# Four fused graph layers on one core: one score burst per attention layer, double v, E-transpose and output buffers, and a new order on four engines

### What is the reference?

```python
def L0(x):                 # max over nodes
    A = einsum('od,bdn->bon', adj, x); C = A + b[None, :, None]
    pre = A[:, :, None, :] + (C - A)[:, :, :, None]
    return max(relu(pre), axis=-1)
def L1(x):                 # neighbours, then weights
    return einsum('bnd,do->bno', einsum('nm,bmd->bnd', adj, x), weight) + bias
def L2(x):                 # attention "a": 8 heads of 32, mask where adj == 0
    q, k, v = split(x @ w_qkv)
    attn = softmax(where(adj == 0, -inf, q @ k.T * scale))
    o = (attn @ v) @ w_proj + b_proj
    return o + (layernorm(o) * ln_gamma + ln_beta)
def L3(x):                 # attention "c": additive mask
    q, k, v = x @ Wq + bq, x @ Wk + bk, x @ Wv + bv
    attn = softmax(q @ k.T / sqrt(32) + (1 - adj) * -1e9)
    return (attn @ v) @ Wo + bo
x = _layernorm(x + L0(x)); x = _layernorm(x + L1(x))
x = _layernorm(x + L2(x)); x = _layernorm(x + L3(x))
```

### What was edited?

- The scores of both items of a layer (16 heads) are one burst of 32 matmuls under one wait for the four S banks, where they were two bursts of 16 at different places of the turn.
- `pT` and `oT` exist once per layer, and `v` twice per layer. v of layer a moves one turn later.
- The values products of both layers stand in one stretch, a and c in alternation, and the output projections follow each other.
- The order of pieces in the turn is new on TensorE, ScalarE, VectorE and GpSimd, and so is the allotment of PSUM banks. The neighbours product of L1 is issued at the end of the turn before. The store lags by 8 turns.
- The weights are staged in tiles of their own and not in the attention tiles; the common wait for all constants is replaced by one wait ahead of each weight's first use. Ten turns precede the hardware loop, where it was eight.

```diff
-LAG = {"L0": 0, "L1": 1, "a": 2, "a_tail": 3, "a_out": 4, "c": 5, "c_tail": 6}
-LAST_LAG = 7
+PERIOD = 2
+HEAD = 10
+LAST_LAG = 8
 S_BANKS = (2, 3, 4, 5)
-USES = [
-    ("xT_c", "c", (0,)), ("yT", "L1", (1,)), ("S_a1", "a_tail", S_BANKS), ("pv_c", "c_tail", (1,)),
-    ("q_c", "c", (0,)), ("k_c", "c", (3,)), ("proj_c", "c_tail", (2,)), ("h1", "L1", (4,)),
-    ("v_c", "c", (1,)), ("S_c0", "c", S_BANKS), ("xT_a", "a", (1,)), ("A0", "L0", (0,)),
-    ("S_c1", "c", S_BANKS), ("q_a", "a", (1,)), ("pv_a", "a_tail", (0,)), ("k_a", "a", (2,)),
-    ("proj_a", "a_tail", (5,)), ("v_a", "a", (0,)), ("S_a0", "a", S_BANKS),
-]
-TURNS = [
-    ("c", 0, 1), ("c", 0, 0), ("c", 1, 1), ("c", 1, 0),
-    ("a", 0, 0), ("a", 0, 1), ("a", 1, 0), ("a", 1, 1),
-]
-ORDER = [u for u, _, _ in USES]
-NAMES = [u for u in ORDER if u[:2] != "S_"]
+COPIES = {"oT": 2, "pT": 2, "v": 2}
+BANK = {
+    "yT": 0, "xT_c": 1, "q_c": 1, "k_c": 2, "proj_c": 0, "v_c": 0,
+    "h1": 1, "A0": 3, "xT_a": 4, "q_a": 4, "k_a": 3, "proj_a": 2,
+    "v_a": 0, "pv_c": 1, "pv_a": 0,
+}
+NAMES = list(BANK)
...
+        pT = by_layer("pT", lambda at: [[sb(f"pT_sb{at}{u}{b}", [P, 4, N]) for b in range(PAIR)] for u in range(UNITS)])
+        oT = by_layer("oT", lambda at: halves(f"oT{at}", [P, PAIR, DC, N]))
+        SPLIT = {"xT_a": xT["a"], "xT_c": xT["c"], "yT": yT, "pv_a": [oT["a"]], "pv_c": [oT["c"]]}
...
-            for i in range(PERIOD * HEAD_TURNS):
-                body(i, i)
-            with eng.Fori(HEAD_TURNS, GROUPS // PERIOD) as turn:
+        def absent(num):
+            return not 0 <= num < GROUPS
+        def engine_program(eng, body, left=None):
+            for rep in range(HEAD):
+                body(lambda lag: (rep - lag, rep - lag))
+            with eng.Fori(HEAD // PERIOD, GROUPS // PERIOD) as turn:
                 for p in range(PERIOD):
-                    body(turn * PERIOD + p, PERIOD * HEAD_TURNS + p)
-            for i in range(GROUPS, GROUPS + LAST_LAG):
-                body(i, i)
+                    body(lambda lag: (turn * PERIOD + (p - lag), HEAD + p - lag))
+            if left:
+                left()
+            for rep in range(GROUPS, GROUPS + LAST_LAG + 1):
+                body(lambda lag: (rep - lag, rep - lag))
...
+            def scores(L, g, num):
+                if absent(num):
+                    return
+                pe.wait_ge(drained[f"q_{L}"], g + 1)
+                pe.wait_ge(drained[f"k_{L}"], g + 1)
+                wait_bank(pe, f"S_{L}", g, num)
+                for u in range(UNITS):
+                    for c in range(DC):
+                        for r in range(4):
+                            rows = slice(32 * r, 32 * r + 32)
+                            n = (u * DC + c) * N
+                            last = pe.matmul(S[r][:, n:n + N], of(qT[L], num)[rows, c, u * N:(u + 1) * N],
+                                             of(kT[L], num)[rows, c, u * N:(u + 1) * N], start=True, stop=True)
                 last.then_inc(s_done[L], 1)
-            def turn(L, u, b, i, rep):
-                stage = f"{L}_tail"
-                if not runs(stage, rep):
-                    return
-                g = i - LAG[stage]
...
-            def body(i, rep):
-                if rep == LAG["L1"]:
-                    pe.wait_ge(s_wsplit, 1)
-                if rep == LAG["a"]:
-                    pe.wait_ge(s_wsplit, 2)
+            def body(at):
+                rep = at(0)[1]
+                if rep == 2:
                     bias_through_projection()
-                if rep == LAG["a_tail"]:
-                    pe.wait_ge(s_ready, 1)
-                transpose_input("c", i, rep)
-                turn("c", 0, 1, i, rep)
-                turn("c", 0, 0, i, rep)
-                l1_neighbours(i, rep)
-                turn("c", 1, 1, i, rep)
-                turn("c", 1, 0, i, rep)
-                scores("a", 1, "a_tail", i, rep)
-                values("c", 0, 0, i, rep)
-                values("c", 0, 1, i, rep)
-                values("c", 1, 0, i, rep)
-                values("c", 1, 1, i, rep)
-                queries("c", i, rep)
-                keys("c", i, rep)
-                project_out("c", i, rep)
-                l1_weight(i, rep)
-                project_v("c", i, rep)
-                scores("c", 0, "c", i, rep)
-                turn("a", 0, 0, i, rep)
-                transpose_input("a", i, rep)
-                turn("a", 0, 1, i, rep)
-                l0_product(i, rep)
-                turn("a", 1, 0, i, rep)
-                scores("c", 1, "c", i, rep)
-                turn("a", 1, 1, i, rep)
-                queries("a", i, rep)
-                values("a", 0, 0, i, rep)
-                values("a", 0, 1, i, rep)
-                values("a", 1, 0, i, rep)
-                values("a", 1, 1, i, rep)
-                keys("a", i, rep)
-                project_out("a", i, rep)
-                project_v("a", i, rep)
-                scores("a", 0, "a", i, rep)
-            engine_program(pe, body)
+                turn("c", 0, 0, *at(6))
+                turn("c", 0, 1, *at(6))
+                queries("c", *at(5))
+                project_v("a", *at(3))
+                l0_product(*at(0))
+                transpose_input("a", *at(2))
+                keys("c", *at(5))
+                l1_weight(*at(1))
+                turn("c", 1, 0, *at(6))
+                turn("c", 1, 1, *at(6))
+                scores("c", *at(5))
+                turn("a", 0, 0, *at(3))
+                turn("a", 0, 1, *at(3))
+                project_v("c", *at(5))
+                turn("a", 1, 1, *at(3))
+                turn("a", 1, 0, *at(3))
+                values("a", 0, 0, *at(3))
+                values("a", 0, 1, *at(3))
+                values("c", 0, 0, *at(6))
+                values("c", 0, 1, *at(6))
+                values("a", 1, 0, *at(3))
+                values("a", 1, 1, *at(3))
+                values("c", 1, 0, *at(6))
+                values("c", 1, 1, *at(6))
+                keys("a", *at(2))
+                queries("a", *at(2))
+                project_out("a", *at(3))
+                project_out("c", *at(6))
+                transpose_input("c", *at(4))
+                scores("a", *at(2))
+                l1_neighbours(*at(0))
+            engine_program(pe, body, loop_left)
...
+            def body(at):
+                rep = at(0)[1]
                 if rep == 1:
-                    split_weights(3, N_WEIGHTS)
+                    split_weights(1, 2)
+                if rep == 2:
+                    split_weights(2, 5)
+                if rep == 3:
+                    split_weights(5, N_WEIGHTS)
+                drain_pT("c", 0, 1, *at(6))
+                exps("a", 0, 0, *at(3))
+                drain_q("c", *at(5))
+                exps("a", 0, 1, *at(3))
+                exps("a", 1, 0, *at(3))
+                upper_half("xT_a", *at(2))
+                exps("a", 1, 1, *at(3))
+                drain_pT("c", 1, 0, *at(6))
+                drain_pT("c", 1, 1, *at(6))
+                drain_v("a", *at(3))
+                drain_pT("a", 0, 1, *at(3))
+                drain_pT("a", 0, 0, *at(3))
+                l0_relu(*at(0))
+                drain_v("c", *at(5))
+                drain_pT("a", 1, 1, *at(3))
+                drain_pT("a", 1, 0, *at(3))
+                exps("c", 0, 0, *at(5))
+                upper_half("pv_a", *at(3))
+                upper_half("pv_c", *at(6))
+                exps("c", 0, 1, *at(5))
+                l0_out(*at(0))
+                drain_q("a", *at(2))
+                exps("c", 1, 0, *at(5))
+                upper_half("xT_c", *at(4))
+                exps("c", 1, 1, *at(5))
+                upper_half("yT", *at(0))
+                drain_pT("c", 0, 0, *at(5))
...
+            def body(at):
+                rep = at(0)[1]
+                lower_half("yT", *at(1))
+                mask("a", 1, *at(3))
+                l2_scale(*at(4))
+                invert("c", 1, *at(6))
+                l0_statistics(*at(0))
+                invert("a", 0, *at(3))
+                l0_max(*at(0))
+                drain_k("c", *at(5))
+                lower_half("xT_a", *at(2))
+                l1_residual(*at(1))
+                l2_sum(*at(4))
+                invert("a", 1, *at(3))
+                l1_statistics(*at(1))
+                l3_statistics(*at(7))
+                mask("c", 0, *at(5))
+                mask("c", 1, *at(5))
+                outer_statistics(*at(4))
+                lower_half("pv_a", *at(3))
+                lower_half("pv_c", *at(6))
+                l2_out(*at(4))
+                l3_out(*at(7))
+                drain_k("a", *at(2))
+                l1_out(*at(1))
+                invert("c", 0, *at(5))
+                l2_bias(*at(3))
+                inner_statistics(*at(3))
+                l3_residual(*at(6))
+                lower_half("xT_c", *at(4))
+                mask("a", 0, *at(2))
                 if rep == 0:
```

(215 more changed lines are left out.)

438 lines of the change are left out of this document (163 added, 275 removed).

### Where does the old version spend its time?

One profiled execution on the slowest core, in us unless ns is written; L12 is line 12 of the kernel. 1 busy time (PEld: TensorE's weight loads), 2 busy tenths in 40 slices (PEclk: granted clock), 3 DMA queues, 4 the chain that ended last, 5 costly groups with the idle time before them and its releaser, 6 DMA issues.

```text
span 1714.2 us, 57474 instructions
## 1 busy us (share of the span) xinstructions
PE 1629.8 (95%) x18309; PEld 1435.0 (84%) x18309; DVE 1474.7 (86%) x7635; ACT 1453.7 (85%) x5448; POOL 1128.6 (66%) x1350
## 2 busy tenths in 40 slices
PE   5899999999999999999999999999999999999975
PEld 4688888888888888888888888888888888888864
DVE  5688899898899899889889889989889989988863
ACT  3698988988988988888888898898898898888864
POOL 2567667667667667766766766766766766776552
PEclk9899999999999999999999999999999999999986
DMA  3000000000000000000000000000000000000000
GB/s 103 14 9 26 26 18 18 24 18 18 24 21 15 24 24 12 24 24 12 24 24 12 24 24 18 18 24 18 18 24 22 15 24 24 12 24 13 8 14 19
DMA packets 38636, 37.20 MB, mean 22 GB/s; under 512 B 3264, under 2 KB 38336, under 8 KB 38592
## 3 DMA queue, kind: packets, MB, share of 16 engines
q1 hardware_dynamic: 38592, 36.65, 6.9%
HBM read 19.86 MB, written 16.78 MB: 21 GB/s over the span
## 4 chain that ended last, share of the span: by engine, by line
PE 24%; POOL 24%; issue 20%; ACT 17%; DVE 12%; POOLq 1%; SPq 1%; DMA 0%; DVEq 0%; ACTq 0%
POOL E_c_sb L975 11%; ACT E_c_sb L600 10%; PE S L384 6%; ACT pT_sb L613 4%; PE PT L430 4%; PE GB L370 4%; PE S L370 3%; DVE nt_c_sb L770 3%; PE GB L384 3%; PE S L410 3%; PE GB L448 2%; POOL rstd_nc L992 2%; POOL x1b L980 2%; POOL x2b L980 2%; POOL ox L1046 2%
## 5 line engine op out<-in xcount | busy, mean ns | idle before, releaser
L600 ACT ACTIVATE E_c_sb<-nt_c_sb,nmax_c 128x128 f32<-128x128 f32 x1024 | 397.3, 396 | 4.0 <-DVE nmax_c L770 4.0
L600 ACT ACTIVATE E_a_sb<-nt_a_sb,nmax_a 128x128 f32<-128x128 f32 x1024 | 397.6, 400 | 1.2 <-DVE nmax_a L770 1.2
L975 POOL TENSOR_TENSOR E_c_sb<-E_c_sb,rinv_c 128x1024 f32<-128x1024 f32 x128 | 242.9, 1898 | 219.0 <-DVE rinv_c L781 219.0
L613 ACT COPY pT_sb<-PT 128x512 f32<-128x512 f32 x512 | 287.8, 589 | 72.6 <-PE PT L430 72.5
L975 POOL TENSOR_TENSOR E_a_sb<-E_a_sb,rinv_a 128x1024 f32<-128x1024 f32 x128 | 242.9, 1897 | 91.2 <-DVE rinv_a L781 91.2
L770 DVE CUSTOM_DVE_ANT_0 nt_c_sb<-S,bias_c 128x128 f32<-128x128 f32 x1024 | 226.0, 286 | 9.4 <-issue 8.1
L770 DVE CUSTOM_DVE_ANT_0 nt_a_sb<-S,bias_a 128x128 f32<-128x128 f32 x1024 | 226.1, 287 | 6.8 <-issue 3.6
L600 ACT ACTIVATION_READ_ACCUMULATOR E_a_sb<-nt_a_sb,nmax_a 128x1 f32 x1024 | 203.2, 198 | 0.0
L600 ACT ACTIVATION_READ_ACCUMULATOR E_c_sb<-nt_c_sb,nmax_c 128x1 f32 x1024 | 199.0, 194 | 0.0
L430 PE MATMUL PT<-ident,E_a_sb 128*128 128x128 f32 x1024 | 165.4, 285 | 3.5 <-POOL E_a_sb L975 3.5
L430 PEld LDWEIGHTS PT<-ident,E_a_sb 128*128 128x128 f32 x1024 | 112.0, 142 | 64.2 <-POOL E_a_sb L975 48.7
(11 more groups left out here) (148 smaller groups left out, 5184.2 us busy)
## 6 DMA issues: line engine op xcount, KB each, us to landing
x<-in_x_dram SPq DMA_DIRECT2D x64, 256.0 KB, 2.7
out_dram<-out_sb SPq DMA_DIRECT2D x64, 256.0 KB, 2.2
nt_a_sb<-in_L_gnn_w_qkv_dram SPq DMA_DIRECT2D x1, 768.0 KB, 6.3
nt_c_sb<-in_L_gnn_weight_dram SPq DMA_DIRECT2D x1, 256.0 KB, 3.1
nt_c_sb<-in_L_gnn_w_proj_dram SPq DMA_DIRECT2D x1, 256.0 KB, 6.8
nt_c_sb<-in_L_gnn_Wq_dram SPq DMA_DIRECT2D x1, 256.0 KB, 7.1
nt_c_sb<-in_L_gnn_Wk_dram SPq DMA_DIRECT2D x1, 256.0 KB, 7.3
E_c_sb<-in_L_gnn_Wv_dram SPq DMA_DIRECT2D x1, 256.0 KB, 7.0
```

The source lines that it names most:

```text
L600: last = act.activation(E[L][:, u, h, :], nt[L][:, u, h, :], ACT.Exp, scale=-1.0, bias=nmax[L][:, u, h:h + 1], accum_out=esum[L][:, u, h:h ...
L613: act.copy(pT[u][b][:, :, :], PT[b][:, :, :]).then_inc(pT_copied[L][b], 1)
L975: pool.tensor_tensor(E[L][:, u, :, :], E[L][:, u, :, :], rinv[L][:, u, :].unsqueeze(2).to_broadcast([P, UNIT_HEADS, N]), ALU.mult).then_in ...
```

### What were the times without the change?

| what | value |
|---|---|
| time, median of 3 (range) | 1711.78 us (1711.52 to 1714.37) |
| profiled execution: its time, its span | 1715.99 us, 1714.2 us |
| mean granted TensorE clock | 0.984 of full speed |
| TensorE matmul busy | 1629.8 us, 95% |
| VectorE busy | 1474.7 us, 86% |
| ScalarE busy | 1453.7 us, 85% |
| GpSimd busy | 1128.6 us, 66% |
| TensorE busy tenths in 40 slices | 5899999999999999999999999999999999999975 |

### Did it help?

The edit saved 7.3% of the run time.

The changed kernel took 1586.8 us (median of 4 runs, 1586.06 to 1591.4) against 1712.8 us: a ratio of 0.927, 95% interval 0.9249 to 0.929.

What follows compares the result with a forecast made beforehand. The prediction took TensorE to bound the kernel. Savings of 0.3 us idle time and 0.1 to 0.2 us restarts a turn, 0.45 x 62 turns = 28 us, ends at zero, gave 1685 us, range 1667 to 1711 us.

Steps and rivals of the forecast that it cites:

- TensorE bounds the kernel: In ten turns of the middle TensorE is busy 250.39 of 254.30 us, leaving 0.39 us a turn visibly idle.
- One score burst in place of two saves one restart per layer: In TensorE's turn, joining two score bursts saves about 0.1 us per layer, from 0.73 us against some 0.65 us.
- my sum: Per turn, 0.3 us of idle time and 0.1 to 0.2 us of restarts saved: 0.45 x 62 turns = 28 us.
- The new order puts several microseconds between each producer and its consumer: On TensorE, four to eight microseconds of projections separate producer and consumer; 0.3 us of idle time saved a turn.
- Head and tail at zero: At the ends, weight staging may save a few microseconds and the longer lag cost as much; both put at zero.
- The rival: Late VectorE masks hold the four S banks; TensorE stands some 0.7 us every turn, 1730 us; slower had chance 0.15.

### Why was the prediction wrong?

**The main cause of the gain.** A turn of the loop fell from 25.44 to 23.67 us, 113 of the 125 us by which the span fell. Its larger part as measured, 1.06 us a turn or 68 us in 64 turns, is the order of TensorE's work. With exp, masks, normalisation and PT copies cut to 16 of 128 columns, so that TensorE hardly waits, the old order took 24.55 us and the new one 23.49 us. The old order changes 11 times in a turn between 128x128 matmuls, 32-row scores and 32-column values, the new one 6 times. With the same cut and 8 or 10 changes the turn was 23.81 or 24.27 us; with 6 changes but four more borders between transposes and projections it stayed at 23.49 us. That is 0.16 to 0.21 us a change. The smaller part, 0.71 us a turn or 45 us, is waits for other engines: they cost 0.89 us a turn before and 0.18 us after. The cut only shortens the others' work (ScalarE's busy time by 23%), so the 0.89 us are what it took away and not every wait there was. In the old order two changes of shape still took 0.33 and 0.27 us where all others took 0.20 to 0.21 us. If these 0.19 us a turn are waits that the cut left, the order's part is 0.87 us, 0.17 us a change, and the two parts are about equal.

**TensorE bounds the kernel; it is busy for 250.39 of 254.30 us, so the gain can only be 0.39 us a turn of idle time and some restarts.** This step failed. The time behind a change of shape and part of the waits were inside the busy time. Two readings of the same profile spoke against it. The weight loads were idle for 3.3 us a turn, and that fell to 1.67 us, which accounts for 1.64 of the 1.77 us. The chain that ended last had only 24% TensorE in it, with as much GpSimd. The Trainium skill, "Perfetto Trace Analysis", section "Identifying the Most-Contended Engine", says that the busy share of matmuls is a poor measure of the headroom and that the share of the peak arithmetic rate and the busy share of weight loads should be read instead. This trace agrees as to the weight loads: matmul busy share in the middle went from 98.5% to 99.6%, while weight loads went from 87% to 93%, close to the gain of 7%.

**One score burst in place of two saves one restart per layer, about 0.1 us.** That the join saves TensorE's own time was right. The size was not, nor the reason: a restart after a wait. Its price came from a half burst's 0.73 us against 0.65 us, but 0.73 us is the burst to the end of its last matmul, under which the next piece has already started. Half a burst between other shapes takes 0.66 us to the next start and a whole one 1.11 us, so that joining two saves 0.21 us a layer in the burst alone. And it is the change of shape that costs, with or without a wait. With both bursts split again and the other engines' work cut to 16 columns, the turn went from 23.49 to 24.27 us, 0.78 us for four changes. The values products of both layers in one stretch, which save two changes, were not in my sum at all; taking them apart under the same cut cost 0.32 us. The Trainium skill, "TensorEngine Tiling (Array Packing)", section "Key Properties", says that a change of tiling mode makes TensorE drain, and that a change of tile alone does not. By that rule the count of changes sets the loss, and the runs here agree with 0.16 to 0.21 us for each.

**The new order puts several microseconds between each producer and its consumer, so the waits go.** Right in kind: in ten turns weight loads of E transposes had waited 7.2 and 3.7 us for GpSimd, and after the change GpSimd is not among those waited for. The size, 0.3 us a turn, was too small against 0.71 us, since these waits closed a ring through TensorE, ScalarE, GpSimd and VectorE, in which a late piece comes back to TensorE in the next turn: of the chain that ended last, these engines had 24, 17, 24 and 12%, and after the change TensorE had 91% of it. With nothing but GpSimd's normalisation cut to 16 of 128 columns, the old kernel took 1688.3 us, 0.985 of its full time, and its turn was 0.33 us shorter.

**Head and tail at zero.** They gave about 11 us. No run took apart which edit of the weight staging, the waits or the lags did that.

**The rival: all four S banks at once may cost 0.7 us a turn, and the time is then 1730 us.** It did not happen: the L0 product and the projections around it keep their spacing, and the weight loads wait for the last mask only 2.0 us in ten turns. But the fear of a new wait was sound for this kernel: with the bursts split in the changed order the time was 1659.8 us, and waits, in a ring of TensorE and ScalarE, rose from 0.18 to 0.49 us a turn; with the values of the layers apart it was 1636.1 us, with 24.43 - 23.81 = 0.62 us a turn in waits, for ScalarE's copy out of PT and for VectorE ahead of the neighbours product. The new order has little to spare.

### What carries over to other kernels?

When TensorE looks full, read the idle time of its weight loads and the share that it has of the chain that ended last; where they disagree with the matmul busy share, as in this kernel, do not take that share for the headroom. Count the changes of matmul shape in the loop and join pieces of one shape across layers, giving each layer its own buffers if the join needs them. In a loop of engines with fixed orders, judge a move by the ring it lengthens: shorten the work of all other engines and leave every wait in place, and the difference to the full kernel is the least that the waits cost. Then look in the trace for the waits that are left.

### What did the runs show of the hardware that I had not expected?

- A change between 128x128, 32x128 and 128x32 matmuls costs 0.16 to 0.21 us of TensorE's time at a granted clock of 1.00 (turns of 23.49, 23.81, 24.27 and 24.55 us with 6, 8, 10 and 11 changes), and the profile counts most of it as busy: with 11 changes and the cut TensorE's matmuls are busy for 253.41 of 254.30 us.
- A border between pieces of the same shape costs nothing that can be measured: 23.49 us a turn with and without four more between transposes and projections, and 0.11 us from transpose to transpose with and without a wait that is already met.
- With both score bursts split, so that a piece behind each first half starts 0.66 us later, waits cost 0.31 us more in every turn, though ScalarE and VectorE are busy for only 90 to 91% of it (229.21 and 230.24 of 254.30 us).
